# Rotary scores of long row blocks as pairs of half-height matmuls on TensorE, a values' projection moved into the first row block, and the rotation split over two row blocks

## The diff under test

The key tile krT held the 64 rotary rows once in each head parity's half (the other 64 rows were zero). Now its first half holds the rotary keys twice, on partitions 0 to 63 and 64 to 127, and its second half holds them once with zeros beside them. The queries are written twice too, so that each head's transposed tile qr has its 64 rows on both halves of the partitions; the transposing DMA of a rotation moves twice the columns (1024 for 512), from one qr_row in place of two. For blocks i >= 3 all 128-deep matmuls come first, and then the banks' rotary matmuls in pairs: bank 2c from partitions 0 to 63, bank 2c+1 from partitions 64 to 127. There are 2, 2, 1, 1 and 1 such pairs in blocks 7, 6, 5, 4 and 3. Blocks 0 to 2, and the third bank of blocks 4 and 5, keep the full-height form. The projection of values project_v(h, 2) goes from behind the scores of slot 0 to between its third and fourth bank (the first head apart). VectorE's rotation has its products after slot 4 and its sums after slot 5, and SyncE issues its transpose after slot 6 in place of slot 3.

```diff
--- before.py
+++ after.py
@@ -194,6 +194,7 @@
         oT = at("oT", [128, 32 * NT], BF16, R1)
         c_kvT = at("c_kvT", [128, 4 * SEQ], BF16, R2)
         c_qT = at("c_qT", [128, 12 * NT], BF16, R3)
+
         krT = at("krT", [128, 2 * SEQ], BF16, R4)
 
 
@@ -213,12 +214,13 @@
         wqr = [at(f"wqr{k}", [128, 1536], BF16, R5 + 10 * KB + 3 * KB * k) for k in range(2)]
         kn = [at(f"kn{k}", [128, SEQ], BF16, R5 + 16 * KB + 4 * KB * k) for k in range(2)]
         qn = [at(f"qn{k}", [128, NT], BF16, R5 + 24 * KB + 2 * KB * k) for k in range(2)]
-        qr = [at(f"qr{k}", [128, NT], BF16, R5 + 28 * KB + 2 * KB * k) for k in range(2)]
-        v = [at(f"v{k}", [128, SEQ], BF16, R5 + 32 * KB + 4 * KB * k) for k in range(2)]
-        qr_a = at("qr_a", [128, 512], F32, R5 + 40 * KB)
-        qr_b = at("qr_b", [128, 512], F32, R5 + 42 * KB)
-        qr_row = [at(f"qr_row{k}", [128, 512], BF16, R5 + 44 * KB + KB * k) for k in range(2)]
-        o_row = [at(f"o_row{k}", [128, 512], BF16, R5 + 48 * KB + KB * k) for k in range(2)]
+
+        qr = [at(f"qr{k}", [128, 2 * NT], BF16, R5 + 28 * KB + 4 * KB * k) for k in range(2)]
+        v = [at(f"v{k}", [128, SEQ], BF16, R5 + 36 * KB + 4 * KB * k) for k in range(2)]
+        qr_a = at("qr_a", [128, 512], F32, R5 + 44 * KB)
+        qr_b = at("qr_b", [128, 512], F32, R5 + 46 * KB)
+        qr_row = at("qr_row", [128, 1024], BF16, R5 + 48 * KB)
+        o_row = [at(f"o_row{k}", [128, 512], BF16, R5 + 50 * KB + KB * k) for k in range(2)]
         P, PT = [], []
         off = R5 + 52 * KB
         for i in range(8):
@@ -500,9 +502,12 @@
                 ve.tensor_tensor(kr_b[:].rearrange("p (a n) -> p a n", a=2), kr, st, ALU.mult
                                  ).then_inc(a_prod, 1)
                 ve.wait_ge(a_prod, 2 * (t + 1))
-                ve.tensor_tensor(kr_pad[t % 2][:, 64:96], kr_a[:, 0:32], kr_b[:, 32:64], ALU.subtract
+                twice = kr_pad[t % 2][:, 0:128].rearrange("p (e n) -> p e n", e=2)
+                ve.tensor_tensor(twice[:, :, 0:32], kr_a[:, 0:32].unsqueeze(1).broadcast_to([128, 2, 32]),
+                                 kr_b[:, 32:64].unsqueeze(1).broadcast_to([128, 2, 32]), ALU.subtract
                                  ).then_inc(a_rope, 1)
-                ve.tensor_tensor(kr_pad[t % 2][:, 96:128], kr_a[:, 32:64], kr_b[:, 0:32], ALU.add
+                ve.tensor_tensor(twice[:, :, 32:64], kr_a[:, 32:64].unsqueeze(1).broadcast_to([128, 2, 32]),
+                                 kr_b[:, 0:32].unsqueeze(1).broadcast_to([128, 2, 32]), ALU.add
                                  ).then_inc(a_rope, 1)
 
             for t in range(2):
@@ -576,8 +581,8 @@
                 for m in range(4):
                     pe.transpose(ps_tr[:, m * 128:m * 128 + 128],
                                  ckv_row[t % 2][:, m * 128:m * 128 + 128], ident[:])
-                pe.transpose(ps_tr[:, 512:640], kr_pad[t % 2][:, 64:192], ident[:])
-                pe.transpose(ps_tr[:, 640:768], kr_pad[t % 2][:, 0:128], ident[:]).then_inc(a_tr, 1)
+                pe.transpose(ps_tr[:, 512:640], kr_pad[t % 2][:, 0:128], ident[:])
+                pe.transpose(ps_tr[:, 640:768], kr_pad[t % 2][:, 64:192], ident[:]).then_inc(a_tr, 1)
 
             pe.wait_ge(const_ld, 32)
             for t in range(17):
@@ -699,25 +704,38 @@
                 if s >= 2:
                     pe.wait_ge(s_exp, s - 1)
                 keys = kn[h % 2]
-                rope = krT[:, (h % 2) * SEQ:(h % 2) * SEQ + SEQ]
                 q_n = qn[h % 2][:, p * 128:p * 128 + 128]
-                q_r = qr[(h // 2) % 2][:, p * 128:p * 128 + 128]
+                q_r = qr[(h // 2) % 2][:, p * 256 + (h % 2) * 128:p * 256 + (h % 2) * 128 + 128]
+
+                def out_of(b):
+                    if b == 0 and i > 0:
+                        return bank(fb).rearrange("p (c n) -> p c n", c=2)
+                    return bank(fb + b)[:, 0:min(512, 256 * (i + 1) - 512 * b)]
+
+                def columns(t, b):
+                    if b == 0 and i > 0:
+                        return t.rearrange("p (c n) -> p c n", n=256)[:, 0:i + 1:i, :]
+                    if b == 0:
+                        return t[:, 0:256]
+                    return t[:, (4 * b - 2) * 128:min((4 * b + 2) * 128, 2 * i * 128)]
+
+
+
+                pairs = nb // 2 if i >= 3 else 0
                 for b in range(nb):
                     if p == 0 and b == 3 and s >= 1:
+
+                        project_v(h, 2)
                         pe.wait_ge(s_exp, s)
-                    if b == 0 and i == 0:
-                        out = bank(fb)[:, 0:256]
-                        kk, rr = keys[:, 0:256], rope[:, 0:256]
-                    elif b == 0:
-                        out = bank(fb).rearrange("p (c n) -> p c n", c=2)
-                        kk = keys[:].rearrange("p (c n) -> p c n", n=256)[:, 0:i + 1:i, :]
-                        rr = rope.rearrange("p (c n) -> p c n", n=256)[:, 0:i + 1:i, :]
-                    else:
-                        c0, c1 = (4 * b - 2) * 128, min((4 * b + 2) * 128, 2 * i * 128)
-                        out = bank(fb + b)[:, 0:c1 - c0]
-                        kk, rr = keys[:, c0:c1], rope[:, c0:c1]
-                    pe.matmul(out, q_n, kk, start=True, stop=False)
-                    pe.matmul(out, q_r, rr, start=False, stop=True).then_inc(s_mm, 1)
+                    pe.matmul(out_of(b), q_n, columns(keys[:], b), start=True, stop=False)
+                    if b >= 2 * pairs:
+                        pe.matmul(out_of(b), q_r, columns(krT[:, SEQ:2 * SEQ], b), start=False, stop=True
+                                  ).then_inc(s_mm, 1)
+                for c in range(pairs):
+                    for e in range(2):
+                        pe.matmul(out_of(2 * c + e), q_r[64 * e:64 * e + 64, :],
+                                  columns(krT[64 * e:64 * e + 64, 0:SEQ], 2 * c + e), start=False, stop=True
+                                  ).then_inc(s_mm, 1)
 
             def values(s):
                 h, p = divmod(s, 8)
@@ -760,7 +778,7 @@
                         if h == 0:
                             project_v(0, 0)
                             project_v(0, 1)
-                        project_v(h, 2)
+                            project_v(0, 2)
                     if more and p == 2:
                         project_k(h + 1, 0)
                     if more and p == 5:
@@ -800,12 +818,9 @@
 
         @blk.vector
         def _(ve):
-            n_r = [0]
-
-            def rotate(half):
-
-                n = n_r[0]
-                n_r[0] += 1
+            def rotary_products(n):
+
+                half = n % 2
                 g = rotary_group(n)
                 k = g % 2
                 ve.wait_ge(pj_mm, g + 1)
@@ -820,16 +835,24 @@
                 ve.tensor_tensor(qr_b[:].rearrange("p (t a n) -> p t a n", t=4, a=4), src,
                                  st.unsqueeze(2).broadcast_to([128, 4, 4, 32]), ALU.mult
                                  ).then_inc(pj_cp[k], 1)
+
+            def rotary_sums(n):
+
+                g = rotary_group(n)
                 ve.wait_ge(r_prod, n + 1)
-                ve.wait_ge(pj_cp[k], g // 2 + 1)
-                if n >= 2:
-                    ve.wait_ge(qr_ld[n % 2], 16 * (n // 2))
+                ve.wait_ge(pj_cp[g % 2], g // 2 + 1)
+                if n >= 1:
+                    ve.wait_ge(qr_ld[(n - 1) % 2], 16 * ((n + 1) // 2))
                 a = qr_a[:].rearrange("p (t a n) -> p t a n", t=8, a=2)
                 b = qr_b[:].rearrange("p (t a n) -> p t a n", t=8, a=2)
-                o = qr_row[n % 2][:].rearrange("p (t a n) -> p t a n", t=8, a=2)
-                ve.tensor_tensor(o[:, :, 0, :], a[:, :, 0, :], b[:, :, 1, :], ALU.subtract
+                o = qr_row[:].rearrange("p (t e a n) -> p t e a n", t=8, e=2, a=2)
+
+                def twice(x):
+                    return x.unsqueeze(2).broadcast_to([128, 8, 2, 32])
+
+                ve.tensor_tensor(o[:, :, :, 0, :], twice(a[:, :, 0, :]), twice(b[:, :, 1, :]), ALU.subtract
                                  ).then_inc(r_out, 1)
-                ve.tensor_tensor(o[:, :, 1, :], a[:, :, 1, :], b[:, :, 0, :], ALU.add
+                ve.tensor_tensor(o[:, :, :, 1, :], twice(a[:, :, 1, :]), twice(b[:, :, 0, :]), ALU.add
                                  ).then_inc(r_out, 1)
 
             def maxima(s):
@@ -838,7 +861,7 @@
                 fb = first_bank(p)
                 m0 = 0 if i == 0 else 256
                 diag = bank(fb)[:, m0:m0 + 256]
-                ve.wait_ge(s_mm, banks_done(s) + 1)
+                ve.wait_ge(s_mm, banks_done(s) + (2 if i in (4, 5) else 1))
                 ve.tensor_tensor(diag, diag, mask[:], ALU.add).then_inc(s_mask, 1)
                 ve.wait_ge(s_mm, banks_done(s + 1))
                 ve.wait_ge(s_mask, s + 1)
@@ -862,8 +885,9 @@
                                  ).then_inc(o_done, 1)
 
             ve.wait_ge(att_ld, 48)
-            rotate(0)
```

(16 more changed lines are left out.)

## The program it belongs to

```python
    c_q = hidden_states @ w_q_down
    q_nope = (c_q @ w_q_up_nope).reshape(b, s, H, DN).transpose(0, 2, 1, 3)      # H=32, DN=128
    q_rope = (c_q @ w_q_up_rope).reshape(b, s, H, DR).transpose(0, 2, 1, 3)      # DR=64
    c_kv = hidden_states @ w_kv_down
    k_rope = (hidden_states @ w_k_rope)[:, None]
    q_rope = _apply_rope(q_rope, inv_freq, mscale)
    k_rope = _apply_rope(k_rope, inv_freq, mscale)
...
    scores = jnp.einsum('bhsr,btr->bhst', q_lat, c_kv) + jnp.einsum('bhsd,btd->bhst', q_rope, k_rope[:, 0])
    scores = scores / jnp.sqrt(jnp.float32(DN + DR))
    causal = jnp.tril(jnp.ones((s, s), dtype=bool))
    scores = jnp.where(causal, scores, jnp.finfo(scores.dtype).min)
    probs = jax.nn.softmax(scores, axis=-1)
    out_lat = jnp.einsum('bhst,btr->bhsr', probs, c_kv)
    out = jnp.einsum('bhsr,hdr->bhsd', out_lat, wuv)
...
  x = x + s * g
```

## The kernel as it stood

| | before |
|---|---|
| time, median of 3 (lowest to highest) | 2229.29 us (2226.51 to 2231.51) |
| the profiled execution | 2225.85 us, span 2224.3 us |
| TensorE matmul busy | 2100.3 us (94%), 19040 instructions |
| weight loads busy | 1600.7 us (72%) |
| VectorE busy | 1094.7 us (49%) |
| ScalarE busy | 692.4 us (31%) |
| the 16 DMA engines, mean in 40 slices | mostly 8 to 9 tenths |

### Profiler output for the unedited kernel

The page is one execution under the profiler, slowest core; times in us unless marked ns, Lnnn a source line. Parts: engine busy times, 40 slices in busy tenths (PEclk is TensorE's granted clock), DMA queues, the critical chain, the costliest instruction groups (busy, mean ns, idle before and its releaser), DMA issues.

```text
span 2224.3 us, 48870 instructions; the slowest of 8 cores (2219.5 to 2224.3 us)
## 1 busy us (share of the span) xinstructions
PE 2100.3 (94%) x19040; PEld 1600.7 (72%) x19040; DVE 1094.7 (49%) x2288; ACT 692.4 (31%) x1099; POOL 82.5 (4%) x134
## 2 busy tenths in 40 slices
PE   1999999999999999999999648999999999999998
PEld 1788444666666666666666447888888888888887
DVE  3784000566666666666666514444444444443442
ACT  2464000555555555555555401000000000000000
POOL 0000000000000000000000000000000000000000
PEclk9999999999999999999999879999999999999999
DMA  9757643699999898988887899999989999999992
GB/s 217 254 202 182 138 77 56 96 136 137 136 137 133 137 135 138 136 133 133 132 130 129 149 217 213 197 189 193 193 193 193 194 193 193 193 193 179 196 202 53
DMA packets 620833, 358.06 MB, mean 161 GB/s; under 512 B 497088, under 2 KB 567104, under 8 KB 614464
## 3 DMA queue, kind: packets, MB, share of 16 engines
q1 hardware_dynamic: 536992, 232.37, 57.7%
q0 software_dynamic: 43008, 78.13, 24.3%
q10 hardware_dynamic: 40608, 44.44, 7.2%
HBM read 286.17 MB, written 25.17 MB: 140 GB/s over the span
## 4 chain that ended last, share of the span: by engine, by line
PE 91%; DMA 4%; SPq 3%; issue 1%; DVE 1%; ACT 0%; ACTq 0%; DVEq 0%; POOLq 0%
PE ps_all L1091 19%; PE ps_all L1072 19%; PE ps_all L603 7%; PE ps_all L657 7%; PE ps_all L719 6%; PE ps_all L733 6%; PE ps_all L720 6%; PE ps_all L677 5%; PE ps_all L666 5%; PE ps_all L689 4%; PE ps_ka L562 3%; PE ps_kb L564 3%; SPq L1002 2%; DMA xa<-x_ln 2%; PE ps_x L548 1%; DMA wkv_bf<-wkv_t 1%
## 5 line engine op out<-in xcount | busy, mean ns | idle before, releaser
L1091 PE MATMUL ps_all<-wg_r,xnT 128*128 128x256 bf16 x4096 | 452.2, 273 | 7.4 <-DMA wg_r<-w_nat 7.4
L1072 PE MATMUL ps_all<-wo_r,oT 128*128 128x256 bf16 x4032 | 445.2, 273 | 14.7 <-DMA oT<-o_row 14.7
L1152 DVE TENSOR_SCALAR w_nat<-q_st,scz 128x128 bf16<-128x128 int32 x1024 | 267.5, 343 | 370.4 <-DMA wg_r<-w_nat 370.4
L1091 PEld LDWEIGHTS ps_all<-wg_r,xnT 128*128 128x128 bf16 x4096 | 401.8, 98 | 55.2 <-issue 7.7
L1072 PEld LDWEIGHTS ps_all<-wo_r,oT 128*128 128x128 bf16 x4032 | 395.6, 98 | 61.7 <-issue 15.0
L913 ACT ACTIVATE P<-ps_all,negm 128x2048 bf16<-128x2048 f32 (+7 forms) x256 | 313.3, 1225 | 246.0 <-DVE negm L845 246.0
L845 DVE TENSOR_REDUCE negm<-ps_all 128x1 f32<-128x2048 f32 (+7 forms) x256 | 347.7, 1358 | 81.7 <-PE ps_all L720 64.8
L719 PE MATMUL ps_all<-kn,qn 128*128 128x512 bf16 (+1 forms) x640 | 230.4, 360 | 11.5 <-ACT P L913 7.1
L720 PE MATMUL ps_all<-krT,qr 128*128 128x512 bf16 (+1 forms) x640 | 225.3, 360 | 0.0
L842 DVE TENSOR_TENSOR ps_all<-ps_all,mask_sb 128x256 f32<-128x256 f32 x256 | 110.1, 430 | 184.9 <-PE ps_all L720 181.9
L733 PE MATMUL ps_all<-v,PT 128*128 128x128 bf16 x2304 | 173.4, 221 | 25.7 <-DMA PT<-P 22.7
(11 more groups left out here) (64 smaller groups left out, 1491.6 us busy)
## 6 DMA issues: line engine op xcount, KB each, us to landing
q_st<-q_t SPq DMA_DIRECT2D x62, 1024.0 KB, 9.7
xa<-x_ln SPq DMA_DIRECT2D x32, 1024.0 KB, 7.1
wo_r<-wout_t POOLq DMA_DIRECT2D x64, 512.0 KB, 11.9
wh<-wh_t POOLq DMA_DIRECT2D x32, 640.0 KB, 8.6
x_t<-x_ln ACTq DMA_DIRECT2D x64, 256.0 KB, 4.4
out_own<-x_t ACTq DMA_DIRECT2D x64, 256.0 KB, 3.6
wqd_bf<-wqd_t POOLq DMA_DIRECT2D x12, 1024.0 KB, 8.1
xn_scr<-xnT_own SPq DMA_DIRECT2D x1, 8192.0 KB, 28.9
```

Source lines behind the costliest of these rows:

```text
L1072: mm = pe.matmul(bank(rt // 2)[:, (rt % 2) * 256:(rt % 2) * 256 + 256], oT[:, K * NT + rt * 128:K * NT + rt * 128 + 128], wo_r[b % 4][:, k ...
L1091: mm = pe.matmul(bank(4 + rt // 2)[:, (rt % 2) * 256:(rt % 2) * 256 + 256], xnT[:, K * NT + rt * 128:K * NT + rt * 128 + 128], wg_r[b % 4] ...
L1152: op = ve.tensor_scalar(out=w_nat[b % 2][:, w:w + 128], in0=q_st[b % 2][:, w:w + 128], scalar1=scz[oc % 2][:, col:col + 1], scalar2=scz[oc ...
```

## Timing with the edit

The edit cost 15.8% of the run time.

| | before | after |
|---|---|---|
| time, median | 2229.38 us (2226.51 to 2231.51, 6 runs) | 2591.28 us (2576.45 to 2733.99, 6 runs) |
| ratio, 95% interval | | 1.1584 (1.1562 to 1.1606) |
| the profiled execution | 2225.85 us, span 2224.3 us | 2584.58 us, span 2583.0 us |
| TensorE busy | 2100.3 us (94%) | 2142.0 us (83%) |

The kernel became 16% slower. The cores of the profiled execution fall in two sets: cores 0, 2, 4 and 6 take 2570 to 2583 us, the odd ones 2379 to 2391 us.

The account below looks back on a forecast made before the run. The prediction took TensorE as the bound in attention (busy 99.61 of 100 us). Pairs hide 44 us, less 27 us (11 late second halves, 13 switches, 3 slot 0's chain): 17 to 18 us gained, so 2211 us, range 2190 to 2238.

Parts of the forecast that it names:

- A transpose lands in 4.7 us and has four slots, so I expect no wait.: Attention: despite a DMA share of 0.93, a transpose of P lands within its four slots, about 13 us; no wait.
- The moved values' product and the split rotation only shift work.: In each head, moving the values' product and splitting the rotation only shift work; no time was put on them.
- The pairs run side by side.: Half-height rotary matmuls in attention: run fully side by side, they hide 1.39 us a head, 44 us in 32 heads.
- The 11 us of this term: In each of 224 pairs the second half starts 0.05 us late by its weight load, 11 us taken back.
- The switch: Five blocks per head go into half-height and back: 320 switches, 0.04 us showing at each, 13 us taken back.
- my rival: Each of 320 switches exposes the whole 0.17 us, 54 us, giving about 2253 us; slower by over 0.2% had chance 0.2.
- The longer chain of slot 0: Slot 0's mask no longer hides behind later banks, so TensorE waits some 0.1 us a head at slot 2, 3 us.
- The terms taken off: In attention, late second halves 11 us, switches 13 us and slot 0's longer chain 3 us: 27 us off 44.

## Looking back

### Why the prediction was wrong

I forecast 2211 us, 18 us faster; the kernel takes 2591.28 us, 16% slower.

**The main cause.** The change puts another values' product (0.89 us) ahead of the end of slot 0's scores, and slot 0's mask behind the pairs. So the transposing DMA of slot 0's P (128 x 2048) is issued 0.30 us ahead of the 640 KB load of the next weights, and no longer 1.33 us. Before, all 2048 packets of the transpose had started when the load's first packet started; now 609 have in the head looked at (364 to 609 in the middle head of each core), and the rest runs among the load's packets. The two then move 74 GB/s where such DMAs moved 142, and the transpose lands after up to 24.1 us. TensorE waits for one once in nearly every head: 337.4 us in all, for 22.7 before. Two runs show that nothing else is needed. With the load alone issued later (2.04 us behind the transpose) the changed kernel takes 2227.05 us, ratio 0.9973; and the kernel before, with only that transpose issued 0.9 us nearer to the load, takes 2591.32 us.

**The account.** By the profiles' pages, waits for the transposes add 315 us (337.4 for 22.7). After each wait TensorE's clock is at its lower level of 1.2 GHz for a time: granted 0.54 from 800 to 806 us, where the engine stood idle until 805.4 us, 0.61 from 806 to 812 us, and 1.00 from 812 to 818 us; 512-column matmuls start 0.43 us apart in it instead of 0.215. The queries' projection (176.2 to 214.9 us) and the products with v (173.4 to 195.6 us) are longer by 61 us together. The output stage waits 14 us less than before (0.8 for 14.7 us), and the pairs give 6 us. 315 + 61 - 14 - 6 = 356 us, of 359 us by the spans. That it comes so near is partly luck: 143 of TensorE's 19040 matmul records are missing from the profile after, so the 61 us are rough.

**"A transpose lands in 4.7 us and has four slots, so I expect no wait."** This is the step that failed: the prediction put this wait at nothing, and it is 337.4 us, with the lower clock that follows it. It took the median landing time at a given share of the DMA engines as if it were free of what else is in flight. The median did not move (4.6 us), but the transpose of slot 0 took 16 to 24 us in nearly every head of core 0, more than the four slots (about 13 us). Even before, the two were issued 1.33 us apart in nearly every head. The Trainium skill, "DMA: Bandwidth & Descriptors", section "Queues, rings and completion order", says that each DMA engine takes turns between its queues by the packet; by it, a load that starts behind the transpose's packets leaves them alone and one that starts among them is interleaved. The traces agree: where the issues are 1.20, 1.33 and 2.04 us apart, 2046 to 2048 of the transpose's 2048 packets have started ahead of the load's first (the middle head of each core), and it is not late; at 0.30, 0.41 and 0.44 us only 364 to 1827 have, and it is late. But that taking turns would cost half of the throughput is seen only in these runs: 74 GB/s for 142.

**"The moved values' product and the split rotation only shift work."** Shifting was the harm. With the product put back alone, the distance is 1.20 us and the time 2236.02 us; with the pairs taken out alone, it is 0.44 us and the time 2560.81 us. So 0.9 us of the 1.03 us come from the product. Yet the pairs need it: with it put back, TensorE waits 0.6 us a head for an exponential at slot 0's fourth bank, and a head takes 27.10 us, against 26.97 us before and 26.76 us with the product moved and the load issued later. The split rotation and the doubled queries cost nothing that can be seen: without the pairs and with the load issued later, the changed kernel's head takes 26.96 us.

**The pairs run side by side.** Right, and better than the 0.05 us a pair that I took off, for which I had no row: the two matmuls of a pair start 3 to 4 ns apart in the trace, and four half-height matmuls take 0.54 us from their start to the next work's, which is two of 0.22 us and one switch. The 11 us of this term are nothing.

**The switch.** I put one change between full and half height at 0.04 us, a guess within the 0.17 us of an array's fill, and it is 0.10 us: the last full-height matmul ahead of a pair takes 0.31 us to the next start (820.22 to 820.53) instead of 0.215, and the way back takes as much. Ten switches a head are 32 us in all, not 13; my rival, all 0.17 us of each and 2253 us, did not come about either. The Trainium skill, "TensorEngine Tiling (Array Packing)", section "Tiling Modes", says that a change of the tiling mode drains the engine; the trace agrees as far as 0.10 us is lost at each, but it doesn't tell a drain from the weight load, which at a switch starts only 4 ns ahead of its matmul (54 ns elsewhere). A lone pair hides 0.21 us and pays 0.20 us: with pairs only in the two longest blocks, a head took 26.77 us, as with all of them (26.76 us).

**The longer chain of slot 0.** The direction was right, the size too small: with the load issued later, the scores of slot 2 wait 5.9 us in 23 heads, 0.26 us a head or 8 us in all, for 3 us forecast. Of the 1.39 us that the pairs hide in a head, 1.0 us goes to the switches and most of the rest to this wait. The terms taken off are then 0, 32 and 8 us for 11, 13 and 3; 44 less 40 is 4 us, and the pairs measure 6. So without the collision the change would have given 6 us, not 18.

What stays open: why the two DMAs slow each other by so much, and why not alike on all cores. In the changed kernel cores 0, 2, 4 and 6 lose about 190 us more than the odd ones, though the distance is 0.30 us on all eight; where the pairs are out, the odd ones lose more. Nor does the loss follow from the distance alone: in the one head of the changed kernel where the load is issued 0.05 us ahead of the transpose, the transpose lands after 8.5 us and TensorE doesn't wait.

### What to carry to other kernels

When a change moves the end of a block of work, list the DMAs that this end and its neighbours release, and look in the trace at how far apart they are issued. Here a load issued 1.20 us or more behind the transposing DMA of a large tile did no harm and one issued 0.44 us or less behind it cost 15 to 16%, and one semaphore wait keeps them apart (2227 us instead of 2591). A DMA share of 0.9 with a short median landing time is no sign of room; read the longest landing and the GB/s beside the share. And here a pair of half-height matmuls paid only where two shared one switch into the mode and back.

### What was not expected of the hardware

A transposing DMA and a plain load moved 74 GB/s at a share of 1.22 when the load's packets started among the transpose's, against 142 GB/s at 1.08 when they started behind them; whether the one or the other came out hung on less than a microsecond between the issues. Two matmuls on different halves of the rows, into different banks, took no longer than one (0.22 us for both), but each change between full and half height cost 0.10 us.
